# Perceiver kernel: the first cross attention with its context norm folded into the K and V weights and its heads taken in pairs of 64-row strips

### Which function is being tuned?

```python
x = layer_norm(x, ln_x_w, ln_x_b)              # x: context, (4, 2048, 512)
latents = layer_norm(latents, ln_l_w, ln_l_b)  # (4, 128, 512), already normed once
q = latents @ Wq
k, v = jnp.split(jnp.concatenate([x, latents], axis=1) @ Wkv, 2, axis=-1)   # 2176 keys
q, k, v = map(to_heads, (q, k, v))
q = l2norm(q) * q_scale
k = l2norm(k) * k_scale
sim = jnp.where(full_mask, jnp.einsum('bhid,bhjd->bhij', q, k) * 8.0, max_neg)
out = jnp.einsum('bhij,bhjd->bhid', jax.nn.softmax(sim, axis=-1), v)
return layer_norm(to_rows(out) @ Wo, ln_o_w, ln_o_b)
```

### What was edited?

The context comes twice: turned, in chunks of 512 tokens (`ctx_t`), as the operand of the products, and as rows, only for mean and variance. Its norm is folded into the weights: with w and b of the norm, W' = w*W - mean over rows of w*W, so that the mean drops out, 1/sd is a factor of a K or V row, and b@W (cK, cV) is added to it. The folding is done on the chip ahead of the first chunk. Q, K and V of the latents are made ahead for all batches by fp32 products. K and the queries are held in fp32 without high and low parts. Two heads are scored and summed at once, each in 64 rows or columns of the array, and the turned softmax goes back to SM0 in place.

```diff
+            for w in (0, 1):                        # TensorE, ahead of the chunks
+                for k in range(KT):
+                    i = pe.matmul(ps[32 * k:32 * (k + 1), 4 + w, :], folds[:, k, :], kvw[:, k, w * D:(w + 1) * D], start=True, stop=True)
+                i.then_inc(s["fold_pe"], 1)
...
             for b in range(B):
-                product(bank(4 + b), lambda k: zT[:, k, b, 1:N + 1], lambda k: wq_st[:, k, :]).then_inc(s["q_pe"], 1)
+                product(bank(b), latent(b), lambda k: wq_st[:, k, :]).then_inc(s["row_pe"], 1)
...
+                product(bank(4 + b), latent(b), lambda k: kvw[:, k, 0:D]).then_inc(s["row_pe"], 1)
...
+                product(bank(b), latent(b), lambda k: kvw[:, k, D:2 * D]).then_inc(s["vl_pe"], 1)
...
-                            transpose4(bank(t % 2), src).then_inc(xc["t_done"], 1)
...
-                        pe.matmul(o, Qmh[:, p, :], KTh[:, g, lo:lo + w], start=True, stop=False)
-                        pe.matmul(o, Qmh[:, p, :], KTl[:, g, lo:lo + w], start=False, stop=False)
-                        i = pe.matmul(o, Qml[:, p, :], KTh[:, g, lo:lo + w], start=False, stop=True)
+                for h in range(X0.hpg):
+                    strip = slice(h * X0.d, (h + 1) * X0.d)
+                    key = KTlat[strip, g, b * N:(b + 1) * N] if k == 0 else KT0[strip, g, lo:hi]
+                    m = pe.matmul(bank(X0.pair(g, k) * 2 + h, hi - lo), QT[strip, g, b * N:(b + 1) * N], key, start=True, stop=True)
...
-                            i = pe.matmul(bank(7)[:, u * P:(u + 1) * P], PT[:, q % 4, n * P:(n + 1) * P], Vt[:, kt, bass.ds(g * P, P)],
-                                          start=(kt == 0), stop=(kt == X.NT - 1))
+                        m = pe.matmul(ps[h * X0.d:(h + 1) * X0.d, 7, g * N:(g + 1) * N], value, SM0[:, X0.half(b, g), h, lo + j * P:lo + (j + 1) * P],
+                                      start=(k == 0), stop=(k == X0.NB - 1 and j == 3))
...
+            for b in range(B):                      # TensorE's order
+                for c in range(X0.NC):
+                    if c or b == 0:
+                        for t in range(X0.TC):
+                            keys(b, c, t)
+                    values(b, c, 0)
...
+                    values(b, c, 1)
...
+                    for t in range(X0.TC):
+                        turn_keys(b, c, t)
+                    values(b, c, 2)
+                    if c == 0:
+                        score(b, 0, 0)
+                    score(b, 0, c + 1)
+                    values(b, c, 3)
+                for g in range(GROUPS):
+                    for c in range(X0.NC):
+                        if g:
+                            if c == 0:
+                                add(b, g - 1, 0)
+                            add(b, g - 1, c + 1)
+                        if g + 1 < GROUPS:
+                            if c == 0:
+                                score(b, g + 1, 0)
+                            score(b, g + 1, c + 1)
+                        elif b + 1 < B:
+                            keys(b + 1, 0, c)
+                        h = c // 2
+                        if c % 2 == 0:
+                            turn(b, g, h, 1)
+                            turn(b, g, h, 2)
                         else:
+                            turn(b, g, h, 3)
+                            turn(b, g, h, 4)
+                            turn(b, g, h, 0)
+                for k in range(X0.NB):
+                    add(b, GROUPS - 1, k)
...
+                act.activation(r, r, ACT.Exp, scale=8.0, bias=nb0[:, g % 2, h:h + 1],
+                               accum_out=rs0[:, g * X0.hpg + h:g * X0.hpg + h + 1]).then_inc(xc["exp_done"], 1)
...
+                pool.tensor_tensor(zl_[:, :, :], xT_[:, :, :], zh_[:, :, :].bitcast(f32), ALU.subtract).then_inc(xc["zl_ready"], 1)
...
+                dve.scalar_tensor_tensor(krow[:, t, :], bank(n % 2), xrs[:, i % 2, t:t + 1], cK[:, :], ALU.mult, ALU.add).then_inc(s["k_out"], 1)
...
-                pe.wait_ge(*at(X0, "ao_done", B + 1))
-                transpose4(bank(b), z[:, b, :]).then_inc(s["aot_pe"], 1)
```

More of the change, by code:

```diff
@@ L23 @@
 GROUPS = D // P
[L26 to L54, removed]
 HEADS, HD = 16, 32
@@ L61, with columns, evicted, half @@
 TMAX = T // P + E - 1
-X0 = Cross(0, 8, True)
+class Latents:
+    H = 8
+    d = D // H
+    hpg = H // GROUPS
+    CHUNK = 512
+    NC = S // CHUNK
+    TC = CHUNK // P
+    keys = S + N
+    NB = 1 + NC
+    rounds = GROUPS * NB
+    by_act, by_dve = (1, 2, 3, 0), (4,)
+    turns = CT + CT + H * NB
+    @staticmethod
+    def columns(k):
+        return (S, S + N) if k == 0 else ((k - 1) * 512, k * 512)
+    @staticmethod
+    def evicted(own, b, g, h, k):
+        return (b * Latents.H + g * Latents.hpg + h) * len(own) + own.index(k) + 1
+    @staticmethod
+    def half(b, g):
+        return (g + b) % 2
+    @staticmethod
+    def pair(g, k):
+        return 1 if g == 0 else (g * Latents.NB + k + 1) % 2
+    @staticmethod
+    def value_turn(c, t):
+        return 2 * Latents.TC * c + (t if t < 2 else t + Latents.TC)
+    @staticmethod
+    def key_turn(c, t):
+        return 2 * Latents.TC * c + 2 + t
+    @staticmethod
+    def block_turn(g, h, k):
+        return 2 * CT + (g * Latents.hpg + h) * Latents.NB + (1, 2, 3, 4, 0).index(k)
+X0 = Latents
 class Keys:
@@ L183, in perceiver @@
[L183 to L186, removed]
-        cross.close()
+        KT0 = sb("KT0", [P, GROUPS, S], f32, cross)
+        V0 = sb("V0", [P, CT, D], f32, cross)
+        SM0 = sb("SM0", [P, 2, X0.hpg, X0.keys], f32, cross)
+        xTa = sb("xTa", [P, KT, X0.CHUNK], f32, cross)
+        zha = sb("zha", [P, KT, X0.CHUNK], f32r, cross)
+        KTlat = sb("KTlat", [P, GROUPS, T], f32, cross)
@@ new lines, in perceiver @@
+        Vlat = sb("Vlat", [P, B, D], f32, cross)
+        rowx = sb("rowx", [P, 2, D], f32, cross)
+        ksq = sb("ksq", [P, D], f32, cross)
+        mask8 = sb("mask8", [P, S], u8, cross)
+        mbias = sb("mbias", [P, S], bf16, cross)
+        cK = sb("cK", [P, D], f32, cross)
+        cV = sb("cV", [P, D], f32, cross)
+        rs0 = sb("rs0", [P, X0.H], f32, cross)
+        rinv0 = sb("rinv0", [P, X0.H], f32, cross)
+        rT0 = sb("rT0", [X0.H, N], f32, cross)
+        pm0 = sb("pm0", [P, X0.hpg, X0.NB], f32, cross)
@@ new lines, in perceiver @@
+        pmx = sb("pmx", [P, X0.hpg], f32, cross)
+        nb0 = sb("nb0", [P, 2, X0.hpg], f32, cross)
+        xst = sb("xst", [P, X0.TC, 6], f32, cross)
+        xmv = sb("xmv", [P, X0.TC, 2], f32, cross)
+        xsd = sb("xsd", [P, X0.TC], f32, cross)
+        xrs = sb("xrs", [P, 2, X0.TC], f32, cross)
+        kss = sb("kss", [P, X0.TC, X0.H], f32, cross)
+        knm = sb("knm", [P, X0.TC, X0.H], f32, cross)
+        krn = sb("krn", [P, X0.TC, X0.H], f32, cross)
+        wcol = sb("wcol", [P, 2, KT], f32, cross)
@@ new lines, in perceiver @@
+        cross.close()
+        before_SM0 = 4 * KT * D + GROUPS * S + CT * D
+        half_SM0 = X0.hpg * X0.keys
+        oddx = ExitStack()
+        sb("oddx_pad", [P, before_SM0], f32, oddx)
+        xT_o, zh_o = [None, None], [None, None]
+        for h in (0, 1):
+            xT_o[h] = sb(f"xT_o{h}", [P, KT, X0.CHUNK], f32, oddx)
+            zh_o[h] = sb(f"zh_o{h}", [P, KT, X0.CHUNK], f32r, oddx)
+            sb(f"oddx_rest{h}", [P, half_SM0 - 2 * KT * X0.CHUNK], f32, oddx)
+        oddx.close()
@@ new lines, in perceiver, with context_of @@
+        lowx = ExitStack()
+        sb("lowx_pad", [P, before_SM0], f32, lowx)
+        zl_o = [None, None]
+        for h in (0, 1):
+            zl_o[h] = sb(f"zl_o{h}", [P, KT, X0.CHUNK], f32r, lowx)
+            sb(f"lowx_rest{h}", [P, half_SM0 - KT * X0.CHUNK], f32, lowx)
+        zla = sb("zla", [P, KT, X0.CHUNK], f32r, lowx)
+        lowx.close()
+        def context_of(b, c):
+            if c % 2 == 0:
+                return xTa, zha, zla
+            h = 1 - X0.half(b, 0)
+            return xT_o[h], zh_o[h], zl_o[h]
@@ L229, in chunk_of, with part @@
             return xT_odd[h], zh_odd[h], zl_odd[h]
[L230 to L250, removed]
+        kvw = SM0[:, :, :, :].rearrange("p a h n -> p (a h n)")[:, 0:KT * 1024].rearrange("p (k n) -> p k n", k=KT)
+        stage = V0[:, :, :].rearrange("p t n -> p (t n)")
+        def part(lo, hi):
+            return stage[:, lo:hi]
+        wq_st = part(0, 2048).rearrange("p (k n) -> p k n", k=KT)
+        sq_st = part(2048, 4096).rearrange("p (b n) -> p b n", b=B)
+        x_st = part(4096, 6144).rearrange("p (b n) -> p b n", b=B)
+        lat_k = x_st
+        lnw2 = part(6144, 6656)
+        lnb2 = part(6656, 7168)
+        qsc = part(7168, 7232)
+        ksc = part(7232, 7296)
+        ssb = part(7296, 7328).rearrange("p (b h) -> p b h", b=B)
+        nrm = part(7328, 7360).rearrange("p (b h) -> p b h", b=B)
+        kvf = [KT0[:, w, :].rearrange("p (k n) -> p k n", k=KT) for w in (0, 1)]
```

(284 more changed lines are left out.)

735 lines of the change are left out of this document (246 added, 489 removed).

### Where does the old version spend its time?

The page is one execution under the profiler, slowest core; times in us unless marked ns, Lnnn a source line. Parts: engine busy times, 40 slices in busy tenths (PEclk is TensorE's granted clock), DMA queues, the critical chain, the costliest instruction groups (busy, mean ns, idle before and its releaser), DMA issues.

```text
span 2122.7 us, 34105 instructions
## 1 busy us (share of the span) xinstructions
PE 2008.6 (95%) x12686; PEld 1544.1 (73%) x12686; DVE 1044.1 (49%) x2285; ACT 812.8 (38%) x1368; POOL 253.7 (12%) x174
## 2 busy tenths in 40 slices
PE   4999999999999998988899999999999987999998
PEld 2888887978888794653676876876876565777776
DVE  6776686678568665643017217217217475111111
ACT  2343344434433431532247347347337252111111
POOL 1320231043023200000210110110100000000000
PEclk9999999999999999999999999999999998999999
DMA  3100110010011304001010110110111000876763
GB/s 125 40 20 1 40 40 5 15 45 25 0 40 40 114 1 160 1 1 59 21 40 2 40 40 2 41 40 2 41 65 55 23 1 25 309 276 239 278 226 135
DMA packets 72231, 141.72 MB, mean 67 GB/s; under 512 B 5328, under 2 KB 5456, under 8 KB 72144
## 3 DMA queue, kind: packets, MB, share of 16 engines
q1 hardware_dynamic: 71568, 139.45, 19.1%
q10 hardware_dynamic: 576, 1.05, 0.1%
HBM read 138.39 MB, written 2.10 MB: 66 GB/s over the span
## 4 chain that ended last, share of the span: by engine, by line
PE 56%; issue 27%; ACT 7%; POOL 6%; DVE 3%; DVEq 1%; POOLq 0%; ACTq 0%
PE ps L1373 14%; PE ps L1821 6%; PE ps L1707 4%; POOL SM L513 4%; PE ps L1658 3%; PE ps L1660 3%; PE ps L1659 3%; PE ps L1685 3%; ACT SM L778 3%; PE ps L1686 3%; PE ps L1687 3%; PE ps L1698 3%; PE ps L1722 2%; POOL SM L515 2%; PE ps L1470 1%
## 5 line engine op out<-in xcount | busy, mean ns | idle before, releaser
L1230 DVE TENSOR_SCALAR_CACHE_REDUCE SM<-ps 128x512 f32<-128x512 f32 x256 | 164.7, 686 | 250.2 <-PE ps L1698 250.2
L1707 PEld LDWEIGHTS ps<-ident,SM 128*128 128x128 f32 x1024 | 110.4, 140 | 56.7 <-issue 30.9
L513 POOL TENSOR_TENSOR SM<-SM,lnw 128x512 f32<-128x512 f32 x64 | 82.6, 1290 | 532.8 <-DVE SM L920 532.8
L1373 PEld LDWEIGHTS ps<-xeT,w1r 128*128 128x128 f32 x1152 | 134.4, 194 | 11.6 <-issue 11.6
L1707 PE MATMUL ps<-ident,SM 128*128 128x128 f32 x1024 | 131.6, 278 | 10.3 <-ACT SM L785 9.0
L1373 PE MATMUL ps<-xeT,w1r 128*128 128x128 f32 x1152 | 136.8, 277 | 0.8 <-ACT xeT L832 0.8
L1470 PE MATMUL ps<-V,PT 128*128 (+1 forms) x1088 | 136.2, 275 | 1.1 <-DVE PT L1006 1.1
L1470 PEld LDWEIGHTS ps<-V,PT 128*128 128x128 f32 x1088 | 129.3, 192 | 1.7 <-DVE PT L1006 1.7
L778 ACT ACTIVATE SM<-SM,nb 128x2048 f32<-128x2048 f32 x64 | 128.4, 2011 | 0.0
L1821 PE MATMUL ps<-w2r,hT 128*128 128x512 f32 x288 | 128.1, 592 | 0.0
L1421 PE MATMUL ps<-WKh,zhl 128*128 128x512 f32 x272 | 113.1, 416 | 0.6 <-DVE zhl L930 0.6
(11 more groups left out here) (293 smaller groups left out, 4328.9 us busy)
## 6 DMA issues: line engine op xcount, KB each, us to landing
w1r<-in_L_ffn_w SPq DMA_DIRECT2D x36, 1024.0 KB, 5.2
w2r<-in_L_ffn_w SPq DMA_DIRECT2D x36, 1024.0 KB, 7.6
SM<-in_ctx SPq DMA_DIRECT2D x64, 256.0 KB, 2.6
xT<-ctx_t SPq DMA_DIRECT2D x8, 1024.0 KB, 5.1
xT_odd<-ctx_t SPq DMA_DIRECT2D x8, 1024.0 KB, 5.1
Wqkv<-in_L_attn_W_qkv SPq DMA_DIRECT2D x1, 3072.0 KB, 15.9
b2r<-in_L_ffn_b SPq DMA_DIRECT2D x9, 256.0 KB, 9.5
SM<-in_L_xattn_Wkv SPq DMA_DIRECT2D x1, 2048.0 KB, 13.5
```

The costliest lines, as they stand in the source:

```text
L513: pool.tensor_tensor(zt[u], zt[u], lnw[:, :], ALU.mult).then_inc(s["z_ready"], 1)
L1230: dve.tensor_scalar(SM1[:, X1.half(b, g), h, c * X1.CHUNK:(c + 1) * X1.CHUNK], bank(h), 1.0, None, ALU.mult, ALU.max, accum_out=pm[:, h, c ...
L1373: i = pe.matmul(dst, lhs(k), rhs(k), start=(k == 0), stop=(k == KT - 1))
L1707: m = pe.transpose(ps[:, turning(b, n), j * P:(j + 1) * P], SM1[:, X1.half(b, g), h, (4 * q + j) * P:(4 * q + j + 1) * P], ident[:, :])
```

### What were the times without the change?

| what | before |
|---|---|
| time, median of 3 runs | 2125.56 us |
| the profiled execution | 2124.49 us, span 2122.7 us, granted clock 0.983 |
| PE busy | 2008.6 us, 95% of the span |
| DVE busy, ACT busy, POOL busy | 1044.1, 812.8, 253.7 us |
| first matmul of the context's K and V products | starts at 53.51 us |
| one batch of the first cross attention | 58.00 to 245.40 us |
| product with Wo after its last batch | starts at 804.39 us |
| one batch of the second cross attention | 1269.70 to 1428.50 us |

### What happened to the run time?

The edit cost 1.1% of the run time.

The kernel with the change takes 2149.43 us (median of 4 runs, 2147.73 to 2151.71), the kernel before 2125.63 us in the same session: a ratio of 1.0112, interval 1.0095 to 1.013. It is slower by about 24 us.

What follows compares the result with a forecast made beforehand. TensorE was taken to bound the stage: 36 us less work in a 187.4 us batch, taken as 150 us, saves 150 us over four batches; less about 33 us at start and end, gain about 117: 2008 us, range 1982 to 2040.

Steps and rivals of the forecast that it cites:

- TensorE's work falls by 36 us a batch: First cross attention, per batch: latents' tile and turns removed, value products 15 us less, scores 7 us less; together 36 us.
- The value products of two heads: Per batch, 136 value products at 0.22 us become 68 side-by-side sets at 0.23 us: 15 us less.
- the scores: Per batch, three passes over 2176 keys, 23 us, become four fp32 pairs at about 0.91 us for 512 keys: 7 us less.
- The way named for a slower end: 64-wide strips one after the other, 30 us more a batch, and doubled eviction waits, 10: about 2168 us; slower 0.04.
- Start and end cost about 33 us: Ahead of the context and after the last batch: added latents' products and last reciprocals, a net loss of about 33 us.
- The K and V products of the latents: At the start, 32 fp32 products of 512 columns for four batches, about 30 us on the path ahead of the context.
- The waits stay as they are, so 150 us a batch: Batch of 187.4 us falls to 151 with waits unchanged, taken as 150; four batches save 150 us.
- ScalarE and VectorE need about 75 us each and don't bind: Per batch after the change, ACT and DVE need about 75 us each, so neither bounds it.
- the 2008 forecast: Whole kernel: net loss about 33 us, gain about 117, giving 2008 us; faster by over 0.2% 0.95.
- the forecast counted 144: TensorE's products alone in one batch after the change, some 144 us.

### Why was the prediction wrong?

**TensorE's work falls by 36 us a batch: held.** The forecast took it from the count of products. Busy time alone fell by less, from 181.9 to 161.3 us in a batch, because it grows when the clock is low. At the full-clock paces of the traces, 384 context products at 0.227 us, 200 turns at 0.124, 68 pairs of value products at 0.233 and the scores at 1.06 for each of 16 pairs make about 145 us, an estimate, some 37 less than the 181.9 before. The value products of two heads ran side by side as foreseen: the 17 pairs of the last group, 68 instructions, took 3.96 us, 0.23 us a pair, where one 128-wide product took 0.22. Of the terms, the scores were mis-sized: a pair over 512 keys took 1.06 us where 0.91 was reckoned, 2.4 us a batch. The section "Theoretical Speedup" of the page "TensorEngine Tiling (Array Packing)" of the Trainium skill gives up to 2x where the small dimension is at most 64; the value products came close to it, at 1.9x. The way named for a slower end was strips one after the other and doubled waits for evictions. The strips did not run one after the other, and TensorE's waits for evictions were 1.5 us a batch; its idle time did grow, from 5.5 to 26.4 us a batch, but for another reason.

**Start and end cost about 33 us: right as a sum, in part by luck.** The K and V products of the latents took 30.8 us (13.90 and 16.92), as the forecast had it. But the context products begin only 25.2 us later, where about 30 was reckoned, and from the product with Wo to the end it is 8.2 us longer, where about 2 was: 33.4 together. The end is partly GpSimd, which adds the bias to the latents (4.9 us) only after the last sums are spread, where it used to do so during the last heads.

**The waits stay as they are, so 150 us a batch: this step failed.** A batch took 187.7 us. The forecast said that ScalarE and VectorE need about 75 us each and don't bind. By share of time that is so: VectorE was busy 97.5 of the 187.7 us, part of it standing still, and 79.6 once nothing held it. But the norm of a chunk's keys is a chain that starts when the last key tile is done and that TensorE covers with two value tiles, 5.4 us, and in this chain VectorE was stopped by GpSimd. The change had put work of both at the same moment. Before, the product that norms the keys read them from PSUM and took 690 to 693 ns each time; now the keys are first written to SBUF with the bias, so it has two inputs in SBUF and took 1225 ns on average, and 5.03 us at most. And GpSimd's work on the next chunk (its low parts) now comes in one piece of 4.6 us, started in just that moment by the end of ScalarE's pass for the high parts. The clamp ahead of the norm, a maximum over 128x32 numbers, rose to 2.24 us, from a mean of 0.99 for 128x8 numbers before.

The sign of it was in the trace before: there too the clamp of only 8 numbers a row took 1.30 us, and it ended with GpSimd's operation. VectorE, then GpSimd, of the kernel before:

```profile
98.45 1.30 DVE L978 TENSOR_SCALAR knm<-knm 128x8 f32<-128x8 f32 x1 [0.27 <-ACT knm L612]
```

```profile
98.44 1.29 POOL L515 TENSOR_TENSOR SM<-SM,lnb 128x512 f32<-128x512 f32 x1
```

There TensorE had other work in each tile, and the batch ran at a clock of 1.00. Its longest wait in that batch (58.00 to 245.40 us):

```profile
PE ps L1488 <- DVE Qml L956: 1.6, 1, 1.6
```

**The main cause of the measured time** is that hold: VectorE, norming the keys that TensorE waits for, stood still beside GpSimd's operations. With GpSimd's work on the next chunk and on the value biases moved behind the norm of the keys, and nothing else changed, the kernel took 2063.45 us and not 2149.43, and the clamp 0.18 us and not 2.24. From the context's first product to the product with Wo this gave back 80 us: TensorE's listed waits there fell from 101 to 44 us, some 57. The other 23 or so are the clock, whose mean rose from 0.93 to 0.97: TensorE's busy time for the same instructions fell from 650.4 to 626.6 us. So the waits of 3 us were paid for twice, since TensorE ran at the lower of its levels, 1.2 GHz, for some microseconds around each; the keys' turns, 0.12 us apart at full clock, were a median of 421 ns busy against 270 at best.

Loads were not the cause, though the chain that ended last ran through them: with the rows loaded ahead of the chunk the kernel took 2143.04 us, and with the rows ahead and GpSimd's work late 2065.23, no better than with GpSimd's work late alone.

**What is left between 2063 and the 2008 forecast** is again in the waits and the clock. A batch takes 165.9 us with the hold away, 16 above the forecast. TensorE waits 10.9 us of it, where the forecast left about 6: 5.6 for the sums of the batch before, 3.1 for the first exponential, 4 times 0.4 for evictions, and 0.6. It is busy 155.0 us, where the forecast counted 144: 2.4 of that are the scores named above, and most of the rest is a mean clock of 0.96, as in the 16 turns behind the wait for the sums, which take 3.7 us instead of 1.9. A change of VectorE's order did not bring the wait for the sums back: with the rows ahead, GpSimd's work late and the sums handed out before the next chunk's moments, TensorE waited 5.8 us for ScalarE instead, and the kernel took 2066.72 us. What would bring it back is open.

### What carries over to other kernels?

Before work moves between VectorE and GpSimd, or a PSUM operand becomes one in SBUF, ask which of their operations will run at the same moment, not how busy they are: a small operation on the path can wait for a long one that nobody needs yet. The mark in a profile is a tiny operation with the length of a large one, that ends together with an operation of the other engine. And a transfer on the chain that ended last is worth only the slack to the next path behind it; here removing 28 us of waits for rows brought 6.

### What did the runs show of the hardware that was not expected?

A VectorE clamp of 128x32 numbers took 3.17 us beside a 4.6 us GpSimd subtraction and 0.18 us without it; the norm product of 128x512, with two inputs in SBUF, took up to 5.03 us beside GpSimd and 0.68 alone. GpSimd could be held as well: a bias of 128x512 beside such a norm product took 1.72 us, and 1.26 without. Untouched beside GpSimd, at 0.69 us, were four of VectorE's moments of a row tile in SBUF and 28 of its operations that bring scores out of PSUM.

TensorE kept full clock through the first cross attention of the kernel before, where its longest idle gap was 1.65 us. In the changed kernel there were 19 gaps of 2.7 us or more in that part, and with each of them came a stretch at the lower level; in the first chunk of a batch, with a gap of 10 us, the mean was 0.82. In such a stretch products start 0.43 us apart instead of 0.23. A gap of 2.4 us ahead of the context's first product went both ways: behind it the products kept 0.23 us in the changed kernel, and fell to 0.43 about 1 us on with GpSimd's work moved.
